# First stage of an audio tower: the last convolution taps of two neighbouring tiles in two halves of the array's rows

## The chip, the cores and the metric

One core of one Trainium2 chip. The metric is the device time of one execution in microseconds; for the kernel before it was 1018.94 us, the median of three runs (1016.84 to 1020.22).

## What is computed

```python
h = conv1d(x, weight, padding=4) + bias            # x (8, 64, 750), 9 taps, 128 channels out -> (8, 750, 128)
h = h + causal_attention(layernorm(h))             # one head, D_ATT = 64, ends in its own layernorm
h = h + experts_by_token_choice(layernorm(h))      # 8 experts, each takes the 1024 tokens of the highest score
h = h + sigmoid_attention(layernorm(h))            # 8 heads of 16
h = h + experts_by_router(layernorm(h))            # top 1 of 8 experts
```

All in float32. The change lies in the first two lines; the rest of the kernel is the same before and after.

## The kernel before

Four stages run one after the other, each in a block of its own with one program for each engine: convolution with causal attention (`conv_and_causal_attention`), the choice of tokens, the experts of layer 0, and the second layer. The change is in the first.

That stage works on batches of 750 tokens, cut into six tiles of 125. Three kinds of work are interleaved by hand in `step(b, ...)`: **make** for batch b+1 (convolution, norm, transposes, projections of q, k, v), **attend** for batch b, and **close** for batch b-1 (second residual, norm, router logits). One step holds all three for b = 1 to 6. The first call, `step(-1)`, has only make; batch 0 has make and attend, batch 7 attend and close, and a last call only close. Each engine runs its own instructions strictly in the order in which `step` writes them, and waits on semaphores for the others.

The convolution: `xpad` holds x twice, on partitions 0 to 63 as it is and on partitions 64 to 127 one column to the left. So a matmul over 128 rows takes two taps at once, and nine taps are five matmuls a tile (`TAP_PAIRS` = 5). The fifth has only one tap: `w_conv[0:64, 4]` holds its weights, and `w_conv[64:128, 4]` zeros that POOL clears (L544). `make(b, n)` on PE (L320) does the convolution for n = 0, 1, 2, two tiles of 125 each, ten matmuls at L334; n = 3 to 5 are transposes of the normed rows (L340), n = 6 and 7 the projection of q and k (L343). Stationary is a slice of `xpad` (125 columns), moving are the 128 columns of `w_conv[:, m]`.

PSUM has eight banks. The two tiles of a pair share one: pair 0 goes to `ps_make` (bank 6), pair 1 to `ps_close` (bank 7), pair 2 to `ps_make` again. Before make n writes, PE waits on `make_read`: for the counts 0, 0, 1 at n = 0, 1, 2. Bank 1 belongs to the scores of even steps (their last columns, from step 3's scores on), to the output of values 4, and to a transpose of close.

In step i of six, PE issues scores(b, i+1), values(b, i-1), make(b+1, i) for i < 3, then turn_probs(b, i), which transposes the exponentials (L398, L404). values (L415) waits for `y_ready`, that DVE has read the output bank of the one before: values(3) waits for y 2. ACT copies the transposed probabilities (L489) and takes the exponential of the next scores (L471). DVE in step i issues negmax(b, i+1), the row maximum of the new scores (L624), finish(b, i-1), which ends in y (L641), take_conv(b+1, i) for i = 1, 2, 3, and close(b-1, i) (i = 0: L647; i = 1: L653; i = 2: six statistics of L594). So the take of pair g (L610, one operation of 256 columns that adds the bias and writes the residual) comes in step g+1, with two statistics (L594) behind it; after step 3's, `collect` (L600 to L604) hands the variances to POOL, which raises them to the power -1/2 (L558) for ACT's norm (L479).

SP loads x for the first batch (L267, L269), then the conv weights in two pieces and the bias (L278), which count to `conv_loaded`; PE and DVE start when all three are in. The small weights follow on the same queue.

Of the kernel before, what the change touches and what calls it, by code (L numbers as in the profile page):

```python
# [17 lines left out]
D = 128  # L18
# [134 lines left out]
def conv_and_causal_attention(nc, T, x, conv_w, conv_b, wq, bq, wk, bk, wv, bv, gamma, beta, wr,  # L153
# [7 lines left out]
    with ExitStack() as ctx:  # L161
# [6 lines left out]
        CONV_LOADS, LOADS = 3, 9  # L168
# [85 lines left out]
        def make_bank(n):  # L254
            return {1: ps_close, 4: ps[:, 0, :], 5: ps[:, 3, :], 7: ps[:, 2, :]}.get(n, ps_make)
# [16 lines left out]
        def _(sp):  # L272
            sp.wait_ge(pads_zero, 1)
            load_x(sp, x_rows(0))
            for dst, src in ((w_conv[:, 0:4, :], conv_w[0:512, :].rearrange("(m p) d -> p m d", p=128)),
                             (w_conv[0:64, 4, :], conv_w[512:576, :]),
                             (b_conv[:], conv_b.partition_broadcast(TILE))):
                sp.dma_start(dst, src).then_inc(conv_loaded, 16)  # L278
# [40 lines left out]
        def _(pe):  # L319
            def make(b, n):  # L320

                bank = make_bank(n)
                if n == 1:
                    wait(pe, close_read, CLOSES * (b - 2))
                wait(pe, make_read, MAKES * b + (0, 0, 1, 3, 3, 3, 6, 6)[n])
                if n < 3:
                    if n == 0:
                        pe.wait_ge(x_loaded, 32 * (b + 1))  # L330
                    for i in (2 * n, 2 * n + 1):
                        for m in range(TAP_PAIRS):
                            at = TILE * i + 2 * m
                            mm = pe.matmul(bank[0:TILE, D * (i % 2):D * (i % 2) + D], xpad[:, at:at + TILE],  # L334
                                           w_conv[:, m, :], start=(m == 0), stop=(m == TAP_PAIRS - 1))
                elif n < 6:
                    g = n - 3
                    pe.wait_ge(xn_ready, PAIRS * b + g + 1)
                    for i in (2 * g, 2 * g + 1):
                        mm = pe.transpose(bank[:, 128 * (i % 2):128 * (i % 2) + TILE], xn_tile(b, i), T.ident[0:TILE, 0:TILE])  # L340
                else:
                    h = n - 6
                    mm = pe.matmul(bank[:, 0:HALF], w_qk[:], xnT[:, h * HALF:(h + 1) * HALF], start=True, stop=True)  # L343
                mm.then_inc(make_done, 1)
# [108 lines left out]
            pe.wait_ge(mask_made, 6)  # L453
# [86 lines left out]
        def _(pool):  # L540
# [3 lines left out]
            pool.memset(w_conv[C_IN:128, TAP_PAIRS - 1, :], 0.0).then_inc(mask_made, 1)  # L544
            pool.wait_ge(mask_made, 2)
            pool.memset(causal[:], 0.0).then_inc(mask_made, 1)
            pool.wait_ge(mask_made, 3)
            pool.memset(qT[D_ATT:128, :], 0.0).then_inc(mask_made, 1)
            pool.wait_ge(mask_made, 4)
            pool.memset(kT[D_ATT:128, :], 0.0).then_inc(mask_made, 1)  # L550
            pool.wait_ge(mask_made, 5)
# [34 lines left out]
        def _(dve):  # L586
# [19 lines left out]
            def take_conv(b, i):  # L606
                if 1 <= i <= 3:
                    g = i - 1
                    dve.wait_ge(make_done, MAKES * b + g + 1)
                    dve.tensor_tensor(T.resid[:, bass.ds(TILES * b + 2 * g, 2), :],  # L610
                                      (ps_close if g == 1 else ps_make)[0:TILE, 0:2 * D].rearrange("p (s d) -> p s d", d=D),
                                      b_conv[:, :].unsqueeze(1).to_broadcast([TILE, 2, D]), ALU.add).then_inc(make_read, 1)
                    stats(lambda t: resid_tile(TILES * b + t), (2 * g, 2 * g + 1), st1)
# [55 lines left out]
            def step(b, has_make, has_attend, has_close):  # L669
                for i in range(TILES):  # L670
                    if has_attend and i < TILES - 1:
                        negmax(b, i + 1)
                    if has_attend and i > 0:
                        finish(b, i - 1)
                    if has_make:
                        take_conv(b + 1, i)
                    if has_close:
                        close(b - 1, i)
                    if has_make and i == 3:
# [1477 lines left out]
```

## Time and profile before

| | before |
|---|---|
| median of three runs | 1018.94 us (1016.84 to 1020.22) |
| the profiled execution | 1017.31 us |
| its span, first to last instruction | 1015.4 us |
| mean granted clock of TensorE | 0.899 |
| PE busy over the span | 799.9 us (79%) |
| DVE busy | 536.1 us (53%) |
| ACT busy | 532.1 us (52%) |
| first convolution, PE | 9.24 to 17.6 us |
| a batch of the first stage with all three kinds of work | 26.0 us |
| end of the first stage's attention on PE | about 242 us |

The profile's page gives each engine's busy time and cuts the span in 40 slices; the timeline lists instructions in order of start, equal neighbours merged, with the idle time before them and what ended it. Ends of matmuls are modelled, so what a group costs on PE is read from its start to the next group's start.

### The profile page before, as it was taken

How to read it: one execution, taken by the hardware profiler on the slowest of the kernel's cores; microseconds unless marked ns; L12 is line 12 of the kernel's file. 1: busy time of each engine (PE TensorE's matmuls, PEld its weight loads, DVE VectorE, ACT ScalarE, POOL GpSimd, SP SyncE). 2: the span in 40 equal slices, each digit the busy share in tenths (PEclk: the TensorE clock that was granted, in tenths of full speed). 3: DMA queues.
4: the chain of work that ended last, by engine and by line, in shares of the span. 5: the costliest groups of instructions: out<-in, count | busy, mean ns of one | idle time of the engine just before them, and what ended most of it. 6: DMA issues, size and time to landing. Idle time of an engine off the chain costs nothing. (4 is left out here: it accounts for less than half of the span.)

```text
span 1015.4 us, 28445 instructions
## 1 busy us (share of the span) xinstructions
PE 799.9 (79%) x10491; PEld 603.5 (59%) x10492; DVE 536.1 (53%) x2145; ACT 532.1 (52%) x1002; POOL 447.0 (44%) x442
## 2 busy tenths in 40 slices
PE   3999999982115987777703999999999999299996
PEld 3787788861002655545501567677677665199995
DVE  1477777773885453332105336656656653455553
ACT  1455555551001332222202899999999999156663
POOL 2112222222005688888753044484483554434443
PEclk9999999996555999898856899999999999699998
DMA  2181111112203344443323554364364361133331
GB/s 57 57 224 47 48 48 48 32 35 68 8 0 80 61 65 66 67 66 67 40 40 107 160 114 110 93 142 110 87 147 110 87 147 34 42 91 91 91 89 33
DMA packets 73174, 78.93 MB, mean 78 GB/s; under 512 B 19611, under 2 KB 61467, under 8 KB 73059
## 3 DMA queue, kind: packets, MB, share of 16 engines
q1 hardware_dynamic: 53251, 58.03, 22.9%
q0 software_dynamic: 19136, 17.96, 9.8%
q8 instruction: 79, 1.29, 0.6%
q10 hardware_dynamic: 672, 1.34, 0.5%
q14 instruction: 36, 0.29, 0.1%
HBM read 46.89 MB, written 30.83 MB: 77 GB/s over the span
## 5 line engine op out<-in xcount | busy, mean ns | idle before, releaser
L1454 ACT ACTIVATE d_weights<-d_ps 125x750 f32<-125x750 f32 x384 | 284.7, 794 | 34.7 <-PE d_ps L1289 24.2
L1289 PE MATMUL d_ps<-d_qs,d_ks 96*32 96x375 bf16 (+1 forms) x3072 | 196.8, 328 | 13.8 <-DMA d_qs<-split_q 12.6
L1381 PE MATMUL d_ps<-d_weights,d_v_wide 125*32 125x188 f32 (+2 forms) x2944 | 192.3, 330 | 1.4 <-issue 1.4
L1381 PEld LDWEIGHTS d_ps<-d_weights,d_v_wide 125*32 125x32 f32 x2944 | 95.1, 111 | 33.0 <-issue 2.5
L997 POOL DMA_INDIRECT residual_rows<-c_ys,c_ids_out x64 | 101.8, 1590 | 25.1 <-issue 20.4
L1289 PEld LDWEIGHTS d_ps<-d_qs,d_ks 96*32 96x32 bf16 (+1 forms) x3072 | 76.7, 96 | 59.1 <-issue 20.3
L1523 POOL DMA_INDIRECT moe_rows<-d_rows,d_place x48 | 59.0, 1229 | 113.0 <-DVE d_place L1688 83.2
L558 POOL TENSOR_TENSOR rs<-ve,minus_half 125x6 f32<-125x6 f32 x24 | 31.9, 1329 | 168.5 <-DVE ve L604 168.5
L986 POOL DMA_INDIRECT c_xs<-x_rows,c_ids x64 | 64.0, 999 | 80.6 <-DVE c_ids L1094 64.8
L1072 ACT ACTIVATE c_hT<-c_ps,c_b 128x512 f32<-128x512 f32 x64 | 44.0, 687 | 97.7 <-PE c_ps L1035 97.3
L1936 POOL DMA_INDIRECT out<-e_out,e_token x54 | 52.4, 971 | 74.5 <-DVE e_out L2039 74.2
L1043 PE MATMUL c_ps<-c_w,c_hT 128*128 128x128 f32 x512 | 69.8, 303 | 1.9 <-ACT c_hT L1072 1.9
L1043 PEld LDWEIGHTS c_ps<-c_w,c_hT 128*128 128x128 f32 x512 | 68.0, 218 | 4.1 <-ACT c_hT L1072 4.1
L1035 PE MATMUL c_ps<-c_xsT,c_w 128*128 128x512 f32 x128 | 67.4, 618 | 0.7 <-ACT c_xsT L1064 0.7
L334 PE MATMUL ps<-w_conv,xpad 128*125 128x128 f32 x480 | 58.0, 278 | 9.2 <-DMA b_conv<-conv_b 9.2
L1101 DVE TENSOR_TENSOR c_ysum<-c_ps,c_b 128x512 f32<-128x512 f32 x16 | 11.1, 691 | 102.5 <-PE c_ps L1043 102.5
L1989 ACT COPY e_w_now<-experts_w 128x516 f32 x54 | 33.6, 622 | 58.4 <-PE d_ps L1958 22.9
L489 ACT COPY probsT<-ps 125x500 f32<-125x500 f32 (+3 forms) x48 | 22.5, 469 | 76.9 <-PE ps L398 63.8
L1958 PE MATMUL d_ps<-e_xT,e_w_now 128*128 128x128 f32 x432 | 60.9, 286 | 1.5 <-ACT e_xT L1994 0.9
L1967 PE MATMUL d_ps<-experts_w,e_hT 128*128 x432 | 60.3, 283 | 2.0 <-issue 1.8
L334 PEld LDWEIGHTS ps<-w_conv,xpad 128*125 128x125 f32 x480 | 55.7, 192 | 9.4 <-DMA b_conv<-conv_b 8.9
L1064 ACT COPY c_xsT<-c_ps 128x512 f32<-128x512 f32 x16 | 9.4, 585 | 97.6 <-PE c_ps L1026 97.6
(276 smaller groups left out, 1548.7 us busy)
## 6 DMA issues: line engine op xcount, KB each, us to landing
e_rows<-moe_rows SPq DMA_DIRECT2D x54, 128.5 KB, 2.1
split_k<-d_parts SPq DMA_DIRECT2D x8, 562.5 KB
d_ks<-split_k SPq DMA_DIRECT2D x16, 281.2 KB
d_qs<-split_q SPq DMA_DIRECT2D x15, 281.2 KB
c_w<-L_ffn_W SPq DMA_DIRECT2D x16, 256.0 KB, 3.2
split_q<-d_parts SPq DMA_DIRECT2D x7, 562.5 KB, 3.8
xpad<-x SPq DMA_DIRECT2D x16, 187.5 KB, 3.1
x_rows<-x SPq DMA_DIRECT2D x8, 375.0 KB
```

The source lines that it names most:

```text
L334: mm = pe.matmul(bank[0:TILE, D * (i % 2):D * (i % 2) + D], xpad[:, at:at + TILE], w_conv[:, m, :], start=(m == 0), stop=(m == TAP_PAIRS - 1))
L986: pool.indirect_dma_start(out=xs[:, r, i, :], out_offset=None, in_=x2_rows[:, :], in_offset=bass.IndirectOffsetOnAxis(ap=ids[:, r, i:i + 1 ...
L997: pool.indirect_dma_start(out=h2_rows[:, :], out_offset=bass.IndirectOffsetOnAxis(ap=ids_out[:, G % RING, i:i + 1], axis=0), in_=ys[:, G % ...
L1035: pe.matmul(ps_h[:, f % 2, :], w1_sb[e % 2][:, 128 * f:128 * f + 128], xsT[:], start=True, stop=True)\
L1043: mm = pe.matmul(ps_y[:, G % 2, 128 * i:128 * i + 128], hT[:, G % 2, f, 128 * i:128 * i + 128], w2_sb[G // PER_EXPERT % 2][:, f, :], start ...
L1289: mm = pe.matmul(out[c:end], lhsT[:, c:end], rhs, tile_position=(0, c), **flags)
L1381: mm = pe.matmul(ps_ao[half][32 * j:32 * j + 32, columns], v_wide[:, i, GROUP_HEADS * g + j, :], weights[:, s % WEIGHT_RING, j, columns], ...
L1454: act.activation(weights[:, s % WEIGHT_RING, 2 * u:2 * u + 2, :], ps_scores[u], ACT.Sigmoid, scale=HEAD_D ** -0.5)\
L1523: pool.indirect_dma_start(out=moe_rows[:, :], out_offset=bass.IndirectOffsetOnAxis(ap=place[:, i:i + 1], axis=0), in_=rows[:, i, :], in_of ...
L1936: pool.indirect_dma_start(out=out_rows[:, :], out_offset=bass.IndirectOffsetOnAxis(ap=token[r][:], axis=0), in_=out[r][:], in_offset=None, ...
L1958: mm = pe.matmul(ps_h[r % 2][f], w1_now[r % 2][:, 128 * f:128 * f + 128], xT[r % 2][:], start=True, stop=True)
L1967: mm = pe.matmul(ps_y[r % 2], hT[r % 2][:, f, :], w2_sb[:, bass.ds(e * (F_TILES * D) + f * D, D)], start=(f == 0), stop=(f == F_TILES - 1))
```

## The change

The two tiles of a pair go into separate banks: (6, 1) for pairs 0 and 1, (6, 7) for pair 2. The first tile's taps run in the order 0, 1, 2, 3, 4 and the second's in the order 4, 0, 1, 2, 3, so the two fifth matmuls are neighbours. Each of these now has 64 rows: the first tile's in rows 0 to 63 of the array, the second's in rows 64 to 127, whose copy of x is one column ahead, hence `at - half`. The weights of the ninth tap are loaded a second time for the upper partitions, in place of POOL's zeros, so `conv_loaded` counts four loads. Since each pair uses the banks of the pair before, PE waits for 0, 1, 2 takes instead of 0, 0, 1. DVE takes pair g in step g, behind close, with two operations of 128 columns in place of one of 256; the collect moves from step 3 to step 2.

```diff
-        CONV_LOADS, LOADS = 3, 9
+        CONV_LOADS, LOADS = 4, 9
...
         def make_bank(n):
-            return {1: ps_close, 4: ps[:, 0, :], 5: ps[:, 3, :], 7: ps[:, 2, :]}.get(n, ps_make)
+            return {4: ps[:, 0, :], 5: ps[:, 3, :], 7: ps[:, 2, :]}.get(n, ps_make)
+
+        def conv_bank(n, half):
+            return ((ps_make, ps[:, 1, :]), (ps_make, ps[:, 1, :]), (ps_make, ps_close))[n][half]
...
-                             (w_conv[0:64, 4, :], conv_w[512:576, :]),
+                             (w_conv[0:C_IN, 4, :], conv_w[512:576, :]), (w_conv[C_IN:128, 4, :], conv_w[512:576, :]),
                              (b_conv[:], conv_b.partition_broadcast(TILE))):
...
-                if n == 1:
+                if n == 2:
                     wait(pe, close_read, CLOSES * (b - 2))
-                wait(pe, make_read, MAKES * b + (0, 0, 1, 3, 3, 3, 6, 6)[n])
+                wait(pe, make_read, MAKES * b + (0, 1, 2, 3, 3, 3, 6, 6)[n])
...
-                        for m in range(TAP_PAIRS):
-                            at = TILE * i + 2 * m
-                            mm = pe.matmul(bank[0:TILE, D * (i % 2):D * (i % 2) + D], xpad[:, at:at + TILE],
-                                           w_conv[:, m, :], start=(m == 0), stop=(m == TAP_PAIRS - 1))
+                        half = i % 2
+                        for m in ((0, 1, 2, 3, 4), (4, 0, 1, 2, 3))[half]:
+                            first, last = m == 4 * half, m == 4 - half
+                            to, at = conv_bank(n, half)[0:TILE, 0:D], TILE * i + 2 * m
+                            if m < TAP_PAIRS - 1:
+                                mm = pe.matmul(to, xpad[:, at:at + TILE], w_conv[:, m, :], start=first, stop=last)
+                            else:
+                                rows = slice(C_IN * half, C_IN * half + C_IN)
+                                mm = pe.matmul(to, xpad[rows, at - half:at - half + TILE], w_conv[rows, m, :],
+                                               start=first, stop=last, tile_position=(C_IN * half, 0))
...
-            pe.wait_ge(mask_made, 6)
+            pe.wait_ge(mask_made, 5)
...
-            pool.memset(w_conv[C_IN:128, TAP_PAIRS - 1, :], 0.0).then_inc(mask_made, 1)
...
             def take_conv(b, i):
-                if 1 <= i <= 3:
-                    g = i - 1
+                if i < 3:
+                    g = i
                     dve.wait_ge(make_done, MAKES * b + g + 1)
-                    dve.tensor_tensor(T.resid[:, bass.ds(TILES * b + 2 * g, 2), :],
-                                      (ps_close if g == 1 else ps_make)[0:TILE, 0:2 * D].rearrange("p (s d) -> p s d", d=D),
-                                      b_conv[:, :].unsqueeze(1).to_broadcast([TILE, 2, D]), ALU.add).then_inc(make_read, 1)
+                    for half in range(2):
+                        take = dve.tensor_tensor(resid_tile(TILES * b + 2 * g + half), conv_bank(g, half)[0:TILE, 0:D], b_conv[:], ALU.add)
+                    take.then_inc(make_read, 1)
...
+                    if has_close:
+                        close(b - 1, i)
                     if has_make:
                         take_conv(b + 1, i)
-                    if has_close:
-                        close(b - 1, i)
-                    if has_make and i == 3:
+                    if has_make and i == 2:
                         collect(st1, mv1, ve1, ve1_done, nm1)
```

## Rows read from the trace of the kernel before

**Rows 1.** The page, busy tenths in 40 equal slices of the span.

```profile
PE   3999999982115987777703999999999999299996
```

**Rows 2.** One batch: length, busy us and count by engine, clock, DMA share, GB/s.

```profile
81.32:107.31 25.99, 24.60 (x178) 20.71 (x177) 18.93 (x80) 14.03 (x39) 5.99 (x5) 1.00 0.18 47
```

**Rows 3.** Timeline of PE, one batch: start us, us, line, names, shapes, count, idle.

```profile
81.80 2.40 PE L334 MATMUL ps<-w_conv,xpad 128*125 128x128 f32 x20
...
85.11 2.35 PE L334 MATMUL ps<-w_conv,xpad 128*125 128x128 f32 x20
87.29 0.38 PE L398 MATMUL ps<-ident,probs 125*125 125x125 f32 x2
...
88.90 2.35 PE L334 MATMUL ps<-w_conv,xpad 128*125 128x128 f32 x20
...
94.99 1.09 PE L415 MATMUL ps<-v,probsT 125*125 125x128 f32 x8
95.91 0.60 PE L398 MATMUL ps<-ident,probs 125*125 125x125 f32 x4
...
97.28 1.36 PE L415 MATMUL ps<-v,probsT 125*125 125x128 f32 x10 [0.66 <-ACT probsT L489]
98.48 0.60 PE L398 MATMUL ps<-ident,probs 125*125 125x125 f32 x4
```

**Rows 4.** Timeline of DVE in the same batch.

```profile
85.03 0.55 DVE L624 TENSOR_REDUCE neg_max<-ps 125x1 f32<-125x375 f32 x1 [1.04 <-PE ps L386]
...
86.06 0.41 DVE L610 TENSOR_TENSOR resid<-ps,b_conv 125x256 f32<-125x256 f32 x1
86.57 0.49 DVE L594 BATCH_NORM_STATS2 st<-resid 125x6 f32<-125x128 f32 x2
87.20 1.66 DVE L653 SCALAR_TENSOR_TENSOR resid<-z,rs,hb 125x128 f32<-125x128 f32 x6
88.78 0.67 DVE L624 TENSOR_REDUCE neg_max<-ps 125x1 f32<-125x500 f32 x1
...
90.56 1.82 DVE L594 BATCH_NORM_STATS2 st<-resid 125x6 f32<-125x128 f32 x8
92.72 0.81 DVE L624 TENSOR_REDUCE neg_max<-ps 125x1 f32<-125x625 f32 x1 [0.34 <-PE ps L386]
...
93.89 0.33 DVE L641 SCALAR_TENSOR_TENSOR y<-ps,row_inv,xn 125x128 f32<-125x128 f32 x1
...
95.94 0.93 DVE L624 TENSOR_REDUCE neg_max<-ps 125x1 f32<-125x750 f32 x1
```

**Rows 5.** Timeline of PE in the last attended batch, without a convolution.

```profile
218.29 0.89 PE L415 MATMUL ps<-v,probsT 125*125 125x128 f32 x6 [0.99 <-DVE y L641]
```

**Rows 6.** Timeline of PE in the second layer, 32-column pieces and undivided transposes.

```profile
565.52 0.49 PE L1381 MATMUL d_ps<-d_weights,d_v_wide 125*32 125x187 f32 x8
565.94 0.54 PE L1301 MATMUL d_ps<-ident,d_xn 125*128 125x125 f32 x3
566.41 0.50 PE L1289 MATMUL d_ps<-d_qs,d_ks 96*32 96x375 bf16 x8
566.74 0.49 PE L1381 MATMUL d_ps<-d_weights,d_v_wide 125*32 125x188 f32 x8
```

**Rows 7.** Timeline of ACT in the batch of rows 3.

```profile
94.34 0.79 ACT L471 ACTIVATE probs<-ps,neg_max 125x625 f32<-125x625 f32 x1
```

**Rows 8.** Timeline of SP's queue, PE and DVE in the first convolution.

```profile
4.88 1.14 SPq L278 DMA_DIRECT2D w_conv<-conv_w  x2
...
6.06 0.53 SPq L278 DMA_DIRECT2D b_conv<-conv_b  x1
...
9.24 8.32 PE L334 MATMUL ps<-w_conv,xpad 128*125 128x128 f32 x60 [9.24 <-DMA b_conv<-conv_b]
...
13.31 0.42 DVE L610 TENSOR_TENSOR resid<-ps,b_conv 125x256 f32<-125x256 f32 x1 [10.77 <-PE ps L334]
...
17.60 0.42 DVE L610 TENSOR_TENSOR resid<-ps,b_conv 125x256 f32<-125x256 f32 x1 [1.18 <-PE ps L334]
```

More of the change, by code:

```diff
@@ L543, in _ @@
             pool.wait_ge(mask_made, 1)
-            pool.memset(w_conv[C_IN:128, TAP_PAIRS - 1, :], 0.0).then_inc(mask_made, 1)
+            pool.memset(causal[:], 0.0).then_inc(mask_made, 1)
             pool.wait_ge(mask_made, 2)
-            pool.memset(causal[:], 0.0).then_inc(mask_made, 1)
+            pool.memset(qT[D_ATT:128, :], 0.0).then_inc(mask_made, 1)
             pool.wait_ge(mask_made, 3)
-            pool.memset(qT[D_ATT:128, :], 0.0).then_inc(mask_made, 1)
+            pool.memset(kT[D_ATT:128, :], 0.0).then_inc(mask_made, 1)
             pool.wait_ge(mask_made, 4)
-            pool.memset(kT[D_ATT:128, :], 0.0).then_inc(mask_made, 1)
-            pool.wait_ge(mask_made, 5)
             pool.affine_select(out=causal[:], in_=causal[:], compare_op=ALU.is_ge, fill=MASKED, base=0,
```

## The prediction

> **What bounds the kernel now.** I read the page's busy shares by slice first [rows 1]. Of the first nine slices, which are the first stage, PE stands at 9 in seven; the other 31 hold code that the change doesn't touch. Then one batch of the stage: from 81.32 to 107.31 us PE is busy for 24.60 of 25.99 us at full granted clock, DVE for 18.93, ACT for 14.03 [rows 2]; the two batches behind it last 25.99 and 26.00 us. PE's timeline of that batch [rows 3] is to be read for start times: a group's distance to the next group is what it costs, since its own busy time has a modelled tail. PE stands still only once before the end phase, 0.66 us at 97.28, for ACT. So PE time saved or added in steps 0 to 2 of a batch reaches the end of the stage, as long as DVE, next in load, is not late. DVE's timeline [rows 4] is to be read for what stands in front of what: where DVE has room, and which result PE wants from it. The batch without a convolution beside it warns of this: with PE's filler gone, PE waited 0.99 us for DVE's y in front of values 2 [rows 5].
>
> **The matrix work: what is saved.** A pair of tiles has 10 matmuls of f32, each two records, 20 in all; from 85.11 to 87.29 us they take 2.18 us, 0.109 us a record [rows 3]. If the two half-height taps run side by side, two records' time goes: 0.22 us a pair. The trace has such side by side work only by columns: four matmuls of 187 columns in f32 (8 records) cost 0.32 us together, from the clean distance of these groups (566.41 to 566.74 is 0.33 for the like) [rows 6], which is about what one alone would cost at 0.109 us for 128 columns (0.109 x 2 x 187/128 = 0.32). So packing itself works in this chip with f32.
>
> **What it adds.** Ahead of and behind each packed couple the array changes its division, and the trace shows what that costs where 32-column pieces meet undivided transposes [rows 6]. The group at 565.52 should be over at 565.84; the transposes start at 565.94, 0.10 late. Three transposes at 0.11 each (from the four at 98.48: 0.60 less a tail of 0.27, over three [rows 3]) would be over at 566.27; the pieces start at 566.41, 0.14 late. The round trip is 0.24 us. In it a load of weights is no longer hidden, and a transpose's is short. What an unhidden f32 load costs stands at 97.28: ten records take 1.20 us to 98.48, where ten hidden ones take 1.09: 0.11 us [rows 3]. So I price each change at 0.10 us of standstill plus 0.11 us of load for the conv's full f32 weights; one of the two is a little over-counted, as the way back of 0.14 us holds a part of the transpose's load, so 0.41 us for both instead of 0.42. Net for a pair: 0.41 - 0.22 = **+0.19 us**. The bounds: with changes that cost nothing -0.22; with changes as above and no side by side work at all +0.41. I take +0.19, since the nearest rows are another division of the same array in the same type. In the steady batch three pairs make +0.57 us.
>
> The Trainium skill, "TensorEngine Tiling (Array Packing)", section Key Properties, says that changing the tiling mode, not just the tile, drains the engine; the 0.10 us at 565.94 agrees, and by this rule the change costs time in every pair. "TensorE: Matmul & The Clock Gate" of the Trainium skill, Part 3, has matmuls in different row groups start some 4 ns apart and run together; taken alone, without the drain, it would give -0.22 us a pair, which is the bound below. No row of this trace has row groups back to back, so neither is decided for rows.
>
> **The order on DVE.** Before, the pairs sat in alternate banks and DVE took each one step late. Now a pair fills two banks that the next pair wants, so PE's make 1 and make 2 wait for DVE's take of the pair before, in the same step's DVE work and behind close. Queued behind those PE waits are the transposes of probs, and behind them ACT's copies and exponentials. Also the last take and the collect of the statistics come before the row maximum of step 3. I work the batch from 81.32 us through with DVE's own distances [rows 4]. A take is now two operations of 128 columns; the one of 256 took 0.41 us (86.06). The trace has no such couple, so I bound it by two: two statistics of 128 columns took 0.49 (86.57), and two of the kind of y take 0.59, one's distance in the six at 87.20 (1.66 less 0.33, over five: 0.26) and one's own 0.33 out of PSUM (93.89). The take grows by 0.08 to 0.18 us; I use 0.14, so 0.55 to its end and 0.65 to the next work, where it was 0.51.
> - Take 0: pair 0 ends at 81.80 + 2.40 + 0.19 = 84.39, take at 84.43, in a hole of DVE (before, it stood idle for 1.04 us up to 85.03). PE wants the banks at 85.11 + 0.19 less a load of 0.11, 85.19; DVE is through at about 85.02. Hidden, by 0.17 us.
> - Statistics 0.46, then the maximum of step 1's scores at 85.54 instead of 85.03; y 0; close from 86.7 for 1.58 us; take 1 at 88.29, through at 88.88. PE wants make 2's banks at 88.90 + 0.38 - 0.11 = 89.17. Hidden, by 0.29 us.
> - The maximum at 89.40 (88.78 before), y 1, six statistics of close (1.37 of the 1.82 us for eight at 90.56), take 2 at 92.14 (0.65), then its statistics and the collect, 1.3 us (from y 2 at 93.89 to the maximum at 95.94 are 2.05, less 0.25 for y and 0.51 for the old take): the next maximum starts at 94.09 where it was 92.72. It ends at 94.90; the exponential behind it began at 94.34 [rows 7] and can now at 94.95, 0.04 us after its own shift by PE, and the transposes that need it come at 95.91 + 0.57 or later: hidden.
> - y 2 ends at 95.59. PE's values 3, at 94.99 + 0.57 = 95.56, waits for just that y; with the lag of 0.04 and a load no longer hidden (0.11) it starts at 95.74: **+0.18 us** of a new wait. Its bounds are 0 (DVE 0.2 us quicker, its two operations at 0.49) and 0.3 (at 0.59: three times 0.04 us more on the chain).
>
> So a batch with make, attend and close costs 0.57 + 0.18 = 0.75 us; there are six (b = 1 to 6): 4.5 us. Batch 0 has no close, DVE is free there: 0.57 us. Batch 7 makes nothing: 0.
>
> **The first convolution** stands alone, nothing hides its waits [rows 8]. (a) One more load stands in SP's queue ahead of conv_b, whose landing starts PE at 9.24 us. Two loads took 4.88 to 6.06, 0.59 us each: +0.59, between 0 (if the long load of conv_w lands last after all) and that. The loads queued behind it are wanted only by the projections, after the norm; the clearing of w_conv that POOL loses lay beside the loads of x and gives nothing. (b) Pair 1 starts only when pair 0 has been read. Pair 0's take started at 13.31, its stream ended some 0.16 earlier plus a lag of 0.04, and pair 1 followed at once, 13.11. Now: 13.31 + 0.55 + 0.04 + 0.11 load = 14.01, +0.90 us; the same for pair 2: 1.8 us. (c) Changes of division: 0.19 twice, and 0.3 for the first pair, which runs slowly (4.07 us from 9.24 to its take, the later two 4.29 us together): 0.7. (d) The last take, 0.14. Sum 0.59 + 1.8 + 0.7 + 0.14 = 3.2 us, all on the chain through DVE, POOL's power and ACT's norm.
>
> **Sum.** 3.2 + 0.6 + 4.5 = 8.3 us. The profiled execution took 1017.31 us (span 1015.4), 1.6 us under the median of 1018.94: 1017.3 + 8.3 = **1025.6 us**, +0.8%.
>
> **The rivals.**
> - *Changing the division costs nothing between rows, and DVE binds instead.* Each pair is 0.22 us shorter. Then take 0 starts 0.41 us earlier and y 2 ends at 95.18, while PE wants it at 94.99 - 0.66 = 94.33 and gets going at 95.33: a batch is 0.34 us longer, all the gain is lost in that wait. First convolution 3.2 less (0.7 + 0.66) = 1.8, batch 0 -0.66, six at 0.34: +3.2, 1020.5 us. For it: PE has no row change in the trace. Against: the column change is plain.
> - *The same, and DVE is in time* (the other side). My DVE chain would have to be too long by 1.0 us per batch: the maximum, y and close would need to overlap their waits better than before. Then seven batches at -0.66 and 1.8 for the start: -2.8 us, 1014.5 us. It decides from the point where y 2 ends by 94.33.
> - *The change doesn't do what it says:* the two half-height matmuls run one behind the other, because loads of full width share one path. Then +0.41 a pair: 7 x 1.23 = 8.6 (DVE no longer late), first convolution 3.2 + 0.7 = 3.9: 12.5 us, 1029.8 us. For it: a full f32 load (0.11 us) is as long as a record, and the packed rows of the trace load only 32 columns each.
>
> **How the numbers follow.** Forecast case 0.52 (1023 to 1028 by its own bounds), DVE-bound 0.20 (1018.5 to 1022.5), in time 0.12, one behind the other 0.16 (1028 to 1032). The range for 8 in 10 leaves out the faster case and a little at the top: 1017 to 1031. What this kernel's measurement can tell from no change is 0.3%, 3.1 us. Slower by more: all of the forecast case but 0.02, all of the last, half of the DVE-bound one and a little: 0.76. Within: half of the DVE-bound, most of the in-time one: 0.19. Faster: 0.05, as even the full gain is only 2.8 us.
>
> **What the profile after would show.** Each pair's distance 2.37 us instead of 2.18, with standstills of about 0.1 us and a load ahead of and behind the packed couple, and the couple's four records started two and two; 1.96 us would be the free change, 2.6 the serial one. PE's values line waiting for DVE's y, about 0.2 us six times; the maximum of step 3 about 1.4 us later within its batch; PE's conv line waiting for DVE's take twice in the first convolution and not later; the first matmul at about 9.8 us. I am wrong if a row change has another price than a column change, or if DVE's distances don't hold in the new order.

## The result, and the profile after

| | before | after |
|---|---|---|
| median of the runs | 1017.89 us (1015.43 to 1020.22) | 1025.68 us (1025.18 to 1028.44) |
| the same kernels again, on another occasion | 1018.29 us | 1025.70 us (1025.14 to 1028.63) |
| a batch with all three kinds of work | 26.0 us | 26.53 us |
| first matmul of the convolution | 9.24 us | 9.85 us |
| first transposes of normed rows | 23.69 us | 29.20 us (27.05 in the second profile) |

The ratio is 1.008, with a 95% interval of 1.0065 to 1.0095; the second set gave 1.0082 (1.0068 to 1.0096). The change makes the kernel slower, by 0.8%.

The page's busy tenths by slice don't show it: of the first nine slices PE stands at 9 in six, where it was seven [rows 1]. The batch does, by the view in windows (columns as in [rows 2]): PE is busy for 0.54 us more, in 0.54 us more of time, DVE for 0.29 us more, ACT as before:

```profile
113.87:140.40 26.53, 25.14 (x180) 20.52 (x179) 19.22 (x84) 14.05 (x39) 5.99 (x5) 1.00 0.17 46
```

Where PE's time went stands in its timeline of a batch, here from steps 0 and 1 and from the end of step 3; the rows answer to 81.80, 85.11, 87.29 and 94.99 of [rows 3]:

```profile
89.21 1.09 PE L340 MATMUL ps<-w_conv,xpad 128*125 128x128 f32 x8
...
91.62 0.27 PE L407 MATMUL ps<-ident,probs 125*125 125x125 f32 x1
...
92.69 1.04 PE L340 MATMUL ps<-w_conv,xpad 128*125 128x128 f32 x8
93.66 0.49 PE L343 MATMUL ps<-w_conv,xpad 64*125 64x128 f32 x4
94.08 1.14 PE L340 MATMUL ps<-w_conv,xpad 128*125 128x128 f32 x8
95.05 0.38 PE L407 MATMUL ps<-ident,probs 125*125 125x125 f32 x2
...
102.86 0.22 PE L395 MATMUL ps<-causal,ident 125*125 125x125 bf16 x1
102.92 1.09 PE L424 MATMUL ps<-v,probsT 125*125 125x128 f32 x8
```

From 92.69 to 95.05 are 2.36 us, where it was 2.18 (85.11 to 87.29). Eight full-height records ahead of the couples take 0.97 us to 93.66 (0.87 at 0.109 each), so 0.10 us of standstill on the way in. The four half-height records take 0.42 (0.22 if two and two run side by side, a load of 0.10 that nothing hides, and 0.10 on the way out). The eight behind take 0.97, with 0.10 for their first load. That the couples run side by side shows in the starts of the four single records, 93.664 and 93.670, then 93.875 and 93.881. Together 0.40 us for one round trip, and 0.22 back: +0.18 a pair. In step 0 (89.21 to 91.62) the pair takes 2.41 us where it took 2.24, +0.17.

DVE's timeline of the same batch, to be read beside [rows 4]:

```profile
95.64 0.48 DVE L618 TENSOR_TENSOR resid<-ps,b_conv 125x128 f32<-125x128 f32 x2
...
98.06 1.26 DVE L601 BATCH_NORM_STATS2 st<-resid 125x6 f32<-125x128 f32 x6
99.23 0.47 DVE L618 TENSOR_TENSOR resid<-ps,b_conv 125x128 f32<-125x128 f32 x2
...
101.10 0.80 DVE L631 TENSOR_REDUCE neg_max<-ps 125x1 f32<-125x625 f32 x1
...
102.25 0.34 DVE L648 SCALAR_TENSOR_TENSOR y<-ps,row_inv,xn 125x128 f32<-125x128 f32 x1
```

A take is 0.49 us, the lower end of what I had given it. The takes lie where the prediction has them, ahead of PE's next need: PE's convolution waits for none in a batch. The batch starts at 88.73 (the group at 89.21, as 81.32 stands to 81.80). y 2 ends at 102.59, 13.86 us into it; PE's values 3 start at 102.92, 0.06 us behind the start of the group before, as in the batch of [rows 3] (94.93 to 94.99). So there is no wait for y 2 here, nor in three more of the six batches. Two batches on it is there, 0.17 us:

```profile
155.91 0.22 PE L395 MATMUL ps<-causal,ident 125*125 125x125 bf16 x1
156.14 1.11 PE L424 MATMUL ps<-v,probsT 125*125 125x128 f32 x8
```

In that batch DVE had stood still for 0.44 us with no other engine named as the cause (before it did so in the same batch, for 0.43 us), and y 2 ended at 155.99; the batch behind it loses 0.07 us in the same place (182.62 to 182.75). The second profile of after has both waits again, in the same two batches. The six batches together take 159.51 us (62.11 to 221.62), where before they took 156.13 (55.23 to 211.36).

The waits of PE in the first stage list the convolution behind DVE twice, both in the first convolution; waits for y as short as the two above are not in that list, which for y is the same as before:

```profile
PE ps L424 <- DVE y L648: 1.4, 2, 1.0
PE ps L340 <- DVE resid L618: 1.2, 2, 0.7
```

The first convolution, timeline of all engines in the profiled execution of after:

```profile
9.85 2.07 PE L340 MATMUL ps<-w_conv,xpad 128*125 128x128 f32 x8 [9.85 <-DMA b_conv<-conv_b]
...
11.84 0.79 PE L343 MATMUL ps<-w_conv,xpad 64*125 64x128 f32 x4
...
15.29 2.07 PE L340 MATMUL ps<-w_conv,xpad 128*125 128x128 f32 x8 [0.66 <-DVE resid L618]
...
20.38 1.14 PE L340 MATMUL ps<-w_conv,xpad 128*125 128x128 f32 x8 [0.58 <-DVE resid L618]
...
21.44 0.49 PE L343 MATMUL ps<-w_conv,xpad 64*125 64x128 f32 x4
```

The two waits for the takes are there (0.66 and 0.58 us), and the late start. Something else shows too: eight records take 1.99 us from 9.85 to 11.84 and from 15.29 as well, but 1.06 from 20.38 to 21.44. So PE ran at half speed (1.2 GHz) at first; by the single records it left that level at about 19.4 us, in the profile of before at about 12.4. This execution took 1028.44 us, 2.8 us more than the median.

### The profile page after: what moved, and what is told of

Read it like the earlier page. It is cut to its first block and busy times, and to the rows that moved or that the text cites. A ratio compares the mean times of both kernels' runs of the same rounds, so it can differ in the third digit from the quotient of the medians.

```text
span 1026.7 us, 28469 instructions
## 1 busy us (share of the span) xinstructions
PE 809.3 (79%) x10491; PEld 605.4 (59%) x10492; DVE 538.5 (52%) x2169; ACT 532.1 (52%) x1002; POOL 445.6 (43%) x441
## 5 line engine op out<-in xcount | busy, mean ns | idle before, releaser
L340 PEld LDWEIGHTS ps<-w_conv,xpad 128*125 128x125 f32 x384 | 48.7, 198 | 14.9 <-DMA b_conv<-conv_b 9.5
```

The costliest lines, as they stand in the source:

```text
L340: mm = pe.matmul(to, xpad[:, at:at + TILE], w_conv[:, m, :], start=first, stop=last)
```

## The experiments

The theory: the change of division costs 0.41 us a pair whatever lies in it, the side by side work gives 0.22 back, and the rest of the loss is the start. Its rivals: the packing is free or serial and the loss comes from the new order (banks, takes, collect); or from the fourth load and the waits of the first convolution. Where nothing else is said, an edit is made to the kernel after. A ratio is to the kernel before as it ran beside the kernel in question. The median of before was 1018.29 us beside the second profile, the one without packing, the one with both couples in the same rows and the one with the taps apart; it was 1016.88 us beside the late collect, the two with banks of batch 0's own, and the one with batch 0's ninth taps in one group.

**The same kernel again** (no edit).

> The changed kernel as it is, for a second profile of its own. In the first one a pair of tiles took 2.36 us on PE (2.18 before), a batch 26.5 us (26.0 before), and the first convolution ran at half of PE's clock until 19.4 us, where the kernel before had the full clock from 12.4 us. Theory A: the steady part is fixed by the change of the array's division and repeats to 0.02 us a pair and 0.1 us a batch; the late clock is a matter of where PE's work falls, and can be 2 to 3 us better in another execution (the other three runs of the changed kernel were 2.8 us shorter than the profiled one). Rival B: the late clock belongs to the new waits in the first convolution, and this profile shows it again with first transposes of xn at 29.2 us.

1025.70 us. The batch is 26.53 us again. Its first convolution:

```profile
9.99 2.07 PE L340 MATMUL ps<-w_conv,xpad 128*125 128x128 f32 x8 [9.99 <-DMA b_conv<-conv_b]
...
14.47 0.49 DVE L618 TENSOR_TENSOR resid<-ps,b_conv 125x128 f32<-125x128 f32 x2 [11.93 <-PE ps L340]
...
15.02 1.14 PE L340 MATMUL ps<-w_conv,xpad 128*125 128x128 f32 x8 [0.66 <-DVE resid L618]
...
20.88 0.49 DVE L618 TENSOR_TENSOR resid<-ps,b_conv 125x128 f32<-125x128 f32 x2 [2.14 <-PE ps L340]
...
27.05 2.19 PE L349 MATMUL ps<-ident,xn 125*128 125x125 f32 x6 [6.20 <-ACT xn L488]
```

The groups from 15.02 on have the full clock (it came at about 13.8 us), and the transposes start at 27.05, not 29.20: 2.15 us of the first profile's loss are the clock of that one execution. So the terms of the start are read from this profile. At the last instruction of the first stage it stands 8.06 us behind before, and its execution took 7.8 us more.

**Everything but the packing.** The ninth tap as a full-height matmul again, in the changed order and banks; POOL clears the upper weights, and the fourth load goes to a spare tile.

```diff
-                             (w_conv[0:C_IN, 4, :], conv_w[512:576, :]), (w_conv[C_IN:128, 4, :], conv_w[512:576, :]),
+                             (w_conv[0:C_IN, 4, :], conv_w[512:576, :]), (w_spare[C_IN:128, :], conv_w[512:576, :]),
...
-                            if m < TAP_PAIRS - 1:
-                                mm = pe.matmul(to, xpad[:, at:at + TILE], w_conv[:, m, :], start=first, stop=last)
-                            else:
-                                rows = slice(C_IN * half, C_IN * half + C_IN)
-                                mm = pe.matmul(to, xpad[rows, at - half:at - half + TILE], w_conv[rows, m, :],
-                                               start=first, stop=last, tile_position=(C_IN * half, 0))
+                            mm = pe.matmul(to, xpad[:, at:at + TILE], w_conv[:, m, :], start=first, stop=last)
```

> The changed kernel with all its banks, waits, order on DVE and its extra load, but the fifth tap again as a matmul of 128 rows with zeros below, so that the array's division never changes. Theory A (the price lies in the change of division): the pair falls back to 2.18 us, the batch to 26.0 us, the whole kernel gets 24 x 0.18 = 4.3 us shorter than the changed one, about 1021.4 us, and what is left against the kernel before, some 3 us, is the first convolution alone. Rival B (the price lies in the new waits for DVE and the new order): the pair stays at 2.36 us or PE's conv line shows waits for DVE in every batch, and the time stays at 1025.7 us.

1022.32 us, ratio 1.0035 (1.0022 to 1.0049). PE's timeline of a batch, the end of its step 3, and the same place two batches on:

```profile
89.53 2.35 PE L340 MATMUL ps<-w_conv,xpad 128*125 128x128 f32 x20
91.71 0.38 PE L403 MATMUL ps<-ident,probs 125*125 125x125 f32 x2
...
99.35 0.22 PE L391 MATMUL ps<-causal,ident 125*125 125x125 bf16 x1
99.57 1.11 PE L420 MATMUL ps<-v,probsT 125*125 125x128 f32 x8
...
152.29 1.11 PE L420 MATMUL ps<-v,probsT 125*125 125x128 f32 x8 [0.35 <-DVE y L646]
```

The pair is 2.18 us again (89.53 to 91.71), so the 0.18 belongs to the packing and not to banks or order. But the batch is 26.18 us, not 25.99. The group at 99.35 takes 0.22 us to the next one, where it took 0.06 (102.86 to 102.92 above): with PE 0.54 us faster, DVE's y 2, which ends at 99.42, comes too late; at 152.29 the same wait is 0.35 us and the row names it. This is the wait that the prediction had placed in after. It is real, but in after the slower PE covers it in four of the six batches.

**The same with the collect in step 3.**

```diff
-                    if has_make and i == 2:
+                    if has_make and i == 3:
                         collect(st1, mv1, ve1, ve1_done, nm1)
```

> The kernel unpacked (full-height fifth tap, new banks and order) with the collect of the statistics back in step 3. In unpacked a batch took 26.19 us where the kernel before took 26.0 us, though its pairs took the same 2.18 us; PE's values 3 started 0.16 us late and twice 0.35 us. Theory A (PE waits there for y 2, which stands on DVE behind take 2 and the collect): without the 0.75 us of collect in front of it the batch is 26.0 us again, 6 x 0.19 = 1.1 us less over the stage. Rival F (the banks or the doubled takes cost it): the batch stays at 26.19 us.

1020.78 us, ratio 1.0039 (1.0025 to 1.0053). By the view in windows:

```profile
82.82:108.82 26.00, 24.60 (x180) 20.72 (x178) 19.30 (x84) 14.03 (x39) 5.99 (x5) 1.00 0.17 46
```

26.00 us, as before: the collect ahead of the maximum of step 3 was the whole 0.18 us. What is left, 2.8 us at the end of the stage by its trace, lies in the first convolution (its transposes start 3.0 us late). Its first and third take:

```profile
14.49 0.49 DVE L616 TENSOR_TENSOR resid<-ps,b_conv 125x128 f32<-125x128 f32 x2 [11.95 <-PE ps L340]
...
20.55 0.49 DVE L616 TENSOR_TENSOR resid<-ps,b_conv 125x128 f32<-125x128 f32 x2 [1.97 <-PE ps L340]
```

These are 6.06 us, and 6.06 again in the kernel with the early collect (14.67 to 20.73). Before takes 4.29 [rows 8]. In all three profiles PE's records in between have the full clock, and nothing is packed, so 1.77 us are the price of the two bank waits.

The medians of these two kernels each stand 4 us above their before; the 1.1 us that the batches save doesn't show in them. Single executions of the kernel with the late collect differ by 3.3 us, which may hide it.

**Half height, but both couples in the same rows.**

```diff
-                                rows = slice(C_IN * half, C_IN * half + C_IN)
-                                mm = pe.matmul(to, xpad[rows, at - half:at - half + TILE], w_conv[rows, m, :],
-                                               start=first, stop=last, tile_position=(C_IN * half, 0))
+                                mm = pe.matmul(to, xpad[0:C_IN, at:at + TILE], w_conv[0:C_IN, m, :],
+                                               start=first, stop=last, tile_position=(0, 0))
```

> The changed kernel with both half-height matmuls of a pair in the array's rows 0 to 63, neighbours as before, so that the division changes as often but the two can't run side by side. The result is the same. Theory A (side by side work saves two records, 0.22 us, the changes cost 0.40 us): the four records between the 128-row groups take 0.62 to 0.64 us from their start to the next group's start instead of 0.41 us, the pair 2.57 us, the kernel 24 x 0.21 = 5.1 us more, about 1031 us. Rival C (the two never ran side by side, the changes are cheap): nothing changes, 2.36 us and 1025.7 us.

1034.13 us, ratio 1.0157 (1.0141 to 1.0172). PE's timeline:

```profile
94.65 0.70 PE L342 MATMUL ps<-w_conv,xpad 64*125 64x128 f32 x4
95.28 1.14 PE L340 MATMUL ps<-w_conv,xpad 128*125 128x128 f32 x8
```

The four half-height records take 0.63 us, where in two row groups they take 0.41: one behind the other they cost two slots of 0.109 more. So in after they do run side by side, and the change does what it says; the rival of serial work is out. The batch is 27.15 us, the 26.53 and three times 0.21. The median is some 3 us above what 24 pairs at 0.21 us explain: in the profiled execution full clock came only behind the first convolution, whose transposes start at 33.01 us. Why it came so late here was not tried; the other runs of this kernel are as long, 1033.1 to 1035.4 us in all.

**The two half-height taps apart**, each as the last of its tile, so that two changes of division back and forth fall in a pair and nothing runs side by side.

```diff
-                        for m in ((0, 1, 2, 3, 4), (4, 0, 1, 2, 3))[half]:
-                            first, last = m == 4 * half, m == 4 - half
+                        for m in range(TAP_PAIRS):
+                            first, last = m == 0, m == 4
```

> The changed kernel with both tiles' taps in the order 0 to 4, so that the two half-height matmuls stand apart and the division changes four times a pair instead of twice, with nothing side by side. Theory A (each change costs 0.09 us of standstill and 0.11 us of a load that isn't hidden): 0.40 us twice on top of the 2.18 us of an unpacked pair, 2.98 us a pair, a batch 28.4 us, the kernel 24 x 0.62 = 15 us more than the changed one, about 1040 us. Rival D (the second change costs nothing, as its load can be taken early, or half-height records are themselves slow): 2.6 us a pair or less, the kernel under 1032 us.

1039.25 us, ratio 1.0209 (1.0193 to 1.0224). PE's timeline:

```profile
91.14 1.09 PE L340 MATMUL ps<-w_conv,xpad 128*125 128x128 f32 x8
92.16 0.48 PE L343 MATMUL ps<-w_conv,xpad 64*125 64x128 f32 x2
92.57 1.14 PE L340 MATMUL ps<-w_conv,xpad 128*125 128x128 f32 x8
93.64 0.48 PE L343 MATMUL ps<-w_conv,xpad 64*125 64x128 f32 x2
94.05 0.37 PE L407 MATMUL ps<-ident,probs 125*125 125x125 f32 x1
94.26 0.80 PE L392 MATMUL ps<-kT,qT 128*125 128x375 f32 x2
```

The pair is 2.91 us from 91.14 to 94.05, and the transpose behind it takes 0.21 where 0.11 is usual: 2.24 + 2 x 0.40 = 3.04 against 3.01. A second round trip costs what the first did; two records alone take 0.41 us just as four do. The price is one of the change, not of what stands in it.

**Batch 0 in banks of its own**, so that its pairs wait for no take.

```diff
+            if isinstance(b, int) and b == 0:
+                return ps[:, ((6, 1), (0, 2), (7, 3))[n][half], :]
...
-                    wait(pe, make_read, MAKES * b + (0, 1, 2, 3, 3, 3, 6, 6)[n])
+                    if not (b == 0 and n < 3):
+                        wait(pe, make_read, MAKES * b + (0, 1, 2, 3, 3, 3, 6, 6)[n])
```

> The changed kernel, but in the first convolution alone (batch 0) the three pairs have six banks of their own, so that PE doesn't wait for DVE there. Theory A (the banks cost two waits of 0.6 us and two loads that aren't hidden, about 0.8 us each): with the full clock from about 13.8 us the convolution from first matmul to its end takes 5.5 us instead of 7.1 us, the first transposes of xn come near 25.5 us instead of 27.05 us, the kernel is 1.6 us shorter than the changed one, about 1024.1 us. Rival B (the waits also hold the clock down): the full clock comes 1 us or more earlier than 13.8 us in this profile. If the late clock of the first profile comes from where PE's work falls and not from the waits, it can show up here too.

1022.87 us, ratio 1.0053 (1.0034 to 1.0072). **And the fourth load on ACT's queue** instead of SP's:

```diff
-                             (w_conv[0:C_IN, 4, :], conv_w[512:576, :]), (w_conv[C_IN:128, 4, :], conv_w[512:576, :]),
+                             (w_conv[0:C_IN, 4, :], conv_w[512:576, :]),
...
+            act.dma_start(w_conv[C_IN:128, 4, :], conv_w[512:576, :]).then_inc(conv_loaded, 16)
```

> As first_own_banks, and the second load of the ninth tap's weights goes from ACT's queue instead of standing on SP's ahead of the bias. Theory A (each load ahead of the bias on SP's queue costs 0.6 us): the first matmul starts at 9.3 us instead of 9.9 us, the whole 0.6 us shorter than first_own_banks. Rival: the loads share the DMA engines, the fourth load costs its time on any queue, and PE starts at 9.8 us or later.

1022.11 us, ratio 1.0046 (1.0031 to 1.0061). Both timelines, the first of the two kernels, then the second:

```profile
9.95 2.07 PE L343 MATMUL ps<-w_conv,xpad 128*125 128x128 f32 x8 [9.95 <-DMA b_conv<-conv_b]
...
20.13 0.49 DVE L621 TENSOR_TENSOR resid<-ps,b_conv 125x128 f32<-125x128 f32 x2 [1.29 <-PE ps L343]
```

```profile
9.58 2.07 PE L343 MATMUL ps<-w_conv,xpad 128*125 128x128 f32 x8 [9.58 <-DMA b_conv<-conv_b]
...
19.84 0.49 DVE L622 TENSOR_TENSOR resid<-ps,b_conv 125x128 f32<-125x128 f32 x2 [1.29 <-PE ps L343]
```

From the first matmul to the last take are 10.18 us, against 10.89 in the second profile of after: 0.71 us less. Full clock came at 15.9 us here and at 13.8 there, which at half speed is 1.05 us of work, so at equal clock the two bank waits cost 1.76 us, as in the kernels without packing (1.77). The full clock did not come earlier without the waits, which was the rival in the expectation.

Moving the load makes the start 0.37 us earlier in these two profiles. But starts of one arrangement differ: the seven profiles with the load on SP's queue start at 9.74 to 10.29 us (9.97 in the mean), the four with it on ACT's at 9.30 to 9.62 (9.46), and the one profile of before at 9.24. So the load on SP's queue costs about 0.5 us, and what is left against before is no more than that spread.

**And the ninth taps of batch 0 in one group**, six half-height matmuls first, then 24 full ones.

```diff
+                    if b == 0 and n == 0:
+                        for i in range(TILES):
+                            half, at = i % 2, TILE * i + 2 * 4
+                            rows = slice(C_IN * half, C_IN * half + C_IN)
+                            pe.matmul(conv_bank(i // 2, half, 0)[0:TILE, 0:D], xpad[rows, at - half:at - half + TILE],
+                                      w_conv[rows, 4, :], start=True, stop=False, tile_position=(C_IN * half, 0))
```

> As own_banks_act_load, and the six half-height matmuls of the first convolution stand together ahead of the full ones, so that the division changes once instead of three times while still six records are saved. Theory A (a change costs by the change, not by the matmul): at full clock one round trip of 0.40 us is below the 0.66 us saved; against own_banks_act_load two round trips fall away, 0.8 us at full clock and more at the low one, so the convolution from its first matmul to its end is 0.8 to 1.4 us shorter. Rival E (each packed couple costs 0.40 us by itself): the same length.

1021.95 us, ratio 1.0043 (1.003 to 1.0056).

```profile
9.34 1.65 PE L341 MATMUL ps<-w_conv,xpad 64*125 64x128 f32 x12 [9.34 <-DMA b_conv<-conv_b]
...
18.18 0.49 DVE L628 TENSOR_TENSOR resid<-ps,b_conv 125x128 f32<-125x128 f32 x2 [0.68 <-PE ps L349]
```

From the first matmul to the last take 8.84 us instead of 10.26: 1.42 less, of which two round trips are 0.8 and a full clock that came 1.2 us earlier is 0.6. The medians hardly show it, 0.16 us, with runs of either kernel 2 us apart.

**All six ninth taps in one group in every batch**, behind the first tile's four full taps, with one bank shared by three pairs in columns of their own; collect in step 3; the start as in the kernel above.

```diff
+                        for m in range(TAP_PAIRS - 1):
+                            at = TILE * i + 2 * m
+                            mm = pe.matmul(conv_bank(n, half, b), xpad[:, at:at + TILE], w_conv[:, m, :],
+                                           start=(b > 0 and n == 0 and half == 0 and m == 0), stop=(m == TAP_PAIRS - 2),
+                                           skip_group_check=True)
+                        if n == 0 and half == 0 and b > 0:
+                            wait(pe, close_read, CLOSES * (b - 2))
+                            for i in range(TILES):
+                                ninth(i, i == 1 or i == 5)
```

> The six half-height matmuls of a batch stand together in step 0, in every batch, so that the division changes twice a batch instead of six times. The pairs keep banks 6 and 1 (7 for the last), each pair in columns of its own, so their waits stay; the collect is back in step 3, and the first convolution has its own banks and the load on ACT's queue. Theory A (a round trip costs 0.40 us whatever it carries, each packed couple gives back 0.22 us): 0.40 - 0.66 = -0.26 us a batch against undivided work, so 25.74 us where the kernel before takes 26.0 and the changed one 26.5; six batches and one without close give 1.8 us less than before, the first convolution 1 us more: about 1016 us, level with or a little below the kernel before. Rival E (each couple costs 0.40 us by itself): 26.5 us a batch. Rival G (DVE is late: pair 0 ends 0.6 us later and pushes the takes, so PE waits for take 1 or y 2): 25.9 to 26.1 us a batch, with PE's conv or values line waiting for DVE.

1018.28 us beside 1017.96 of before, ratio 1.0004 (0.9994 to 1.0015). PE's timeline:

```profile
83.59 1.09 PE L350 MATMUL ps<-w_conv,xpad 128*125 128x128 f32 x8
84.61 0.92 PE L338 MATMUL ps<-w_conv,xpad 64*125 64x128 f32 x12
85.46 1.14 PE L350 MATMUL ps<-w_conv,xpad 128*125 128x128 f32 x8
86.44 0.27 PE L419 MATMUL ps<-ident,probs 125*125 125x125 f32 x1
...
90.99 2.01 PE L350 MATMUL ps<-w_conv,xpad 128*125 128x128 f32 x16
```

Twelve half-height records take 0.85 us: six slots (0.65) and 0.20, the same as four with their two slots. With 0.10 ahead and 0.10 behind, the round trip is 0.40 us whether it carries two, four or twelve records. The batch is 25.97 us and not the 25.74 of 26.00 + 0.40 - 3 x 0.22: make 2, at 90.99, waits for take 1, as the shorter PE work comes ahead of DVE; its sixteen records take 1.85 us to the transposes at 92.84 instead of 1.75, and start later.

**The same with the last pair in banks that are free earlier**, and the wait for the takes moved to the scores that need those banks.

```diff
-                at = ((6, 1), (6, 1), (6, 7))[n][half]
+                at = ((6, 1), (6, 1), (7, 3))[n][half]
...
-                    wait(pe, make_read, MAKES * b + (0, 1, 2, 3, 3, 3, 6, 6)[n])
+                    wait(pe, make_read, MAKES * b + (0, 1, 0, 3, 3, 3, 6, 6)[n])
...
+                if i >= 4 and b < BATCH - 1:
+                    pe.wait_ge(make_read, MAKES * (b + 1) + i - 2)
```

> As all_grouped, and the last pair goes to banks 7 and 3, so that PE's make 2 doesn't wait for DVE's take of pair 1 (in all_grouped that pair's group took 1.85 us where 16 records with a hidden load take 1.75, and it started 0.13 us late, 0.23 us in all; a batch took 25.96 us). Theory A (a round trip costs 0.40 us, three couples give back 0.66 us, and the wait for take 1 ate the difference): the batch is 25.75 us, up to 25.85 if values 3 then waits for y 2, the stage 1.0 to 1.5 us shorter than in all_grouped, the kernel about 1017 us where before is 1018. Rival H (the 0.23 us only moves to the next wait for DVE): the batch stays at 25.96 us, with the wait at PE's values line.

1017.75 us beside 1018.73, ratio 0.9993 (0.9984 to 1.0003).

```profile
90.86 1.91 PE L350 MATMUL ps<-w_conv,xpad 128*125 128x128 f32 x16
92.61 0.49 PE L421 MATMUL ps<-ident,probs 125*125 125x125 f32 x3
...
96.46 0.22 PE L409 MATMUL ps<-causal,ident 125*125 125x125 bf16 x1
96.63 1.11 PE L438 MATMUL ps<-v,probsT 125*125 125x128 f32 x8
```

```profile
81.73:107.60 25.87, 24.48 (x179) 20.20 (x178) 19.09 (x84) 14.05 (x39) 5.99 (x5) 1.00 0.18 47
```

Make 2 takes 1.75 us, sixteen records at 0.109, so that wait is gone. The three groups of make now take 6.34 us of PE (2.85, 1.74, 1.75), where before they took 6.60: the 0.26 us are there. The batch is 25.87: the group at 96.46 takes 0.17 where 0.06 is usual, the wait for y 2 again, 0.11 us. With it the sum is 25.85. So such a batch gains 0.13 us. But in two of the six the wait for y 2 is 0.47 and 0.33 us, and all six take 155.93 us where before took 156.13. The start still costs 1.3 us up to the first transposes (24.95 against 23.69), and batch 7, the last attended, starts at 213.05 us, 1.7 us later than before (211.36). By its trace, then, the first stage is still the longer one. The kernel is level with before, not measurably faster; the execution that was profiled makes up 2.6 us behind the stage, in code that is the same, and why is open.

## Why the prediction was right, and where it was not

The median, 1025.7 us, is the forecast's 1025.6, and the case behind it is the one that the runs bear out. But one of its terms was wrong, the wait for y 2, which came in two batches of six, and what it added is made up for by a slower start that I had not counted.

| term | forecast | measured |
|---|---|---|
| pair, packing and division | +0.19 | +0.18 (2.36 for 2.18), +0.17 in step 0 |
| wait of values 3 for y 2, a batch | +0.18 | 0 in four batches, +0.17 and +0.07 in two |
| batch 0 | +0.57 | +0.61 |
| six batches | +4.5 | +3.4 (159.49 for 156.13) |
| first matmul | +0.59 | +0.75 (9.99), +0.61 in the first profile |
| first matmul to first take | +0.3 | +0.41 (4.48 for 4.07) |
| first take to third | +2.18 (1.8 and 0.38) | +2.12 (6.41 for 4.29) |
| third take to the transposes | +0.14 | +0.08 |
| transposes to batch 0's convolution | 0 | +0.73 (8.36 for 7.63) |
| the rest of the stage | 0 | 0 |
| sum at the stage's end | +8.3 | +8.1 |

The values from "batch 0" down are from the second profile of after.

- **Side by side in rows.** Right: 0.41 us for four records against 0.63 in the same rows, and the starts of each couple 0.006 us apart. The bound of +0.41 a pair fell with it.
- **The price of changing the division.** Right in size, 0.40 us for 0.41, and in its parts: 0.10 us for each load that nothing hides, and 0.10 us standstill each way. The rule of the Trainium skill, "TensorEngine Tiling (Array Packing)", section Key Properties, that a change of tiling mode drains the engine, agrees with these 0.10 us of standstill. The column change of [rows 6] was a fair stand-in for a row change. The clean distance that the prediction takes for f32, 566.41 to 566.74, is that of a bf16 group; the f32 group behind it takes as long, 566.74 to 567.06.
- **The wait for y 2.** This is the step that failed: it had y 2 end 14.27 us into every batch, and in four of the six it ended at about 13.86. Of the parts, the take is 0.49 us and not 0.55, three of them ahead of y 2; the six statistics take 1.17 us (98.06 to 99.23) where I had scaled 1.37 from a group of eight. PE starts values 3 at 14.19, 0.33 us behind the end of y 2, so nothing was left of the wait. There the prediction's lower bound, 0 with a take of 0.49, was what happened. In the other two DVE was later, with y 2 at 14.21 in the first of them, and the wait came: 0.24 us in all, where the forecast had 1.08. The first of them had taken 26.06 us before already (133.31 to 159.37), where the prediction reads 26.00. The mechanism is real: it cost 0.18 us a batch in the kernel without packing, and went with the collect.
- **DVE's new order.** Takes 0 and 1 are hidden, as said. The maximum of step 3 starts 12.37 us into the batch (101.10) where it was 11.40: 0.97 us later and not 1.37, the same excess as in y 2.
- **The rivals.** Both cases with a free change of division fell with the 0.10 us standstills; the one in which DVE binds shows its mechanism in the kernel without packing, where PE is faster.
- **The first convolution.** 3.2 us forecast, 3.36 in the second profile. Its parts hold within 0.16 us each. The two bank waits were forecast at 1.8 us and are 1.77 in the kernels without packing. The 0.3 us for the first pair is right for another reason than the one given: of the +0.41 up to its take +0.31 are there without packing too (10.29 to 14.67), where PE stays at half speed for 3.8 us of this stretch; before it was 3.1.
- **Left out:** the level of PE's clock at the start. The rows between the first convolution and batch 0 take 0.73 us longer, as PE is back at the lower level over all of that stretch; before it was there only in part (granted clock 0.61 from 23.70 to 31.00 us, and 0.50 from 24.00 to 34.20 in the second profile of after). I had read 1.00 for the early windows and thought no more of it. It stood in for most of the 1.1 us by which the six batches stayed under the forecast (0.8 of it the wait for y, the rest pairs of 0.18 for 0.19), and that is luck.

## What to carry to other kernels

Packing two half-height matmuls into the array pays by slots saved against one price per round trip of the division, here 0.40 us, or nearly four f32 records of 128 columns: one couple loses 0.18 us, three in one group win 0.26, and by the same numbers two are about even. So gather what is packed behind one change, and only then look at what the regrouping does to banks and reads. Before PE is made faster, find which result of the next engine it will then wait for: here y 2 was ready 0.33 us ahead of its reader in after, enough in four batches of six, and late without the packing. And what costs a kernel nothing in its steady part, a load more ahead of the first matmul and a bank shared by neighbours, is paid in full where the work starts alone.

## What the runs showed that was not expected

- At the start of the kernel, the clock's level doesn't follow the program alone. In profiled executions of the first convolution full speed came at 12.4 us (before), 19.4 and 13.8 (after, twice the same program), at 13.8 to 15.9 us in eight of the edited kernels, and behind it altogether (38.9 us) with both couples in the same rows. The view in windows gives 1.00 for these stretches all the same; the length of the records shows it, 1.99 us for eight against 1.06. Between two executions of after this was 2.15 us by the first transposes, as much as several of the edits moved.
- Two DVE operations of 128 columns out of PSUM back to back take 0.49 us where one of 256 took 0.41 [rows 4]: splitting a read costs 0.08 us.
- One load of 32 KB more in the queue in front of the waited-for one made the start about 0.5 us later (seven profiles against four); between executions of one arrangement it moved by up to 0.55 us.
